# Moving image 1's last front groups between gamma's first parts, and most constants behind image 0

**Profile.** The page is one execution under the profiler, slowest core; times in us unless marked ns, Lnnn a source line. Parts: engine busy times, 40 slices in busy tenths (PEclk is TensorE's granted clock), DMA queues, the critical chain, the costliest instruction groups (busy, mean ns, idle before and its releaser), DMA issues.

```text
span 1741.7 us, 35879 instructions
## 1 busy us (share of the span) xinstructions
PE 1677.2 (96%) x14658; PEld 1215.6 (70%) x14658; DVE 1024.4 (59%) x2205; ACT 596.1 (34%) x1017; POOL 758.5 (44%) x516
## 2 busy tenths in 40 slices
PE   5788999999999999999999999999999999999995
PEld 1446777777777777777777767777777777777774
DVE  0225776457744677447755477646774478755552
ACT  1342333333243333433333333333334333332221
POOL 0003435545443544444454443454544355555555
PEclk8899999999999999999999999999999999999998
DMA  9984899888898988989898889988889777788863
GB/s 372 409 326 171 312 347 358 296 325 314 327 371 293 335 321 333 343 280 349 339 330 322 311 305 351 356 304 310 327 326 364 260 253 263 275 289 301 299 236 133
DMA packets 149580, 541.51 MB, mean 311 GB/s; under 512 B 17394, under 2 KB 17657, under 8 KB 149418
## 3 DMA queue, kind: packets, MB, share of 16 engines
q1 hardware_dynamic: 112554, 404.99, 65.1%
q0 software_dynamic: 36864, 134.23, 19.6%
HBM read 404.94 MB, written 134.22 MB: 310 GB/s over the span
## 4 chain that ended last, share of the span: by engine, by line
PE 92%; SPq 2%; ACT 2%; DMA 2%; issue 1%; DVE 1%; POOL 1%; DVEq 0%; POOLq 0%
PE ps L478 52%; PE ps L507 8%; PE ps L528 8%; PE ps L495 7%; PE ps L440 5%; PE ps L577 3%; PE ps L467 1%; PE ps L633 1%; DMA xn<-in_xn 1%; SPq L362 1%; PE ps L569 1%; PE ps L451 1%; PE ps L642 1%; SPq L388 1%; POOL res L418 1%
## 5 line engine op out<-in xcount | busy, mean ns | idle before, releaser
L418 POOL TENSOR_TENSOR res<-res,zs 128x1024 f32<-128x1024 f32 x256 | 611.5, 2389 | 894.3 <-DVE res L994 599.8
L478 PE MATMUL ps<-wrt_sb,xc 128*128 128x256 f32 x4096 | 975.5, 387 | 0.0
L478 PEld LDWEIGHTS ps<-wrt_sb,xc 128*128 128x128 f32 x4096 | 757.2, 191 | 170.6 <-issue 65.7
L994 DVE TENSOR_TENSOR res<-res,ps 128x512 f32<-128x512 f32 x512 | 317.5, 682 | 390.1 <-PE ps L528 390.1
L680 ACT ACTIVATE zs<-ps 128x512 f32<-128x512 f32 x512 | 305.5, 597 | 688.0 <-PE ps L478 686.5
L981 DVE SCALAR_TENSOR_TENSOR zs<-zs,wt,ps 128x256 f32<-128x256 f32 x1024 | 412.4, 475 | 205.5 <-PE ps L507 204.9
L421 POOL DMA_DIRECT2D out<-res x256 | 146.8, 574 | 80.8 <-POOL res L418 69.2
L528 PEld LDWEIGHTS ps<-comb_sb,turned 32*128 32x128 f32 x4096 | 126.3, 186 | 45.9 <-issue 45.1
L528 PE MATMUL ps<-comb_sb,turned 32*128 32x128 f32 x4096 | 150.8, 283 | 3.4 <-DVE res L994 2.8
L507 PE MATMUL ps<-dsb,expand_sb 8*128 8x256 f32 x2048 | 147.0, 401 | 3.5 <-issue 2.0
L680 ACT ACTIVATE dsb<-ps 128x512 f32<-128x512 f32 x144 | 86.0, 597 | 159.5 <-PE ps L495 103.6
(11 more groups left out here) (123 smaller groups left out, 662.7 us busy)
## 6 DMA issues: line engine op xcount, KB each, us to landing
xc<-in_xc SPq DMA_DIRECT2D x256, 512.0 KB, 5.2
res<-in_xm SPq DMA_DIRECT2D x256, 512.0 KB, 6.7
out<-res POOLq DMA_DIRECT2D x256, 512.0 KB, 6.9
xn<-in_xn SPq DMA_DIRECT2D x224, 512.0 KB, 8.3
res<-in_xn SPq DMA_DIRECT2D x32, 512.0 KB, 14.2
fold_sb<-in_fold SPq DMA_DIRECT2D x1, 448.0 KB
spread_m_sb<-in_spread_m SPq DMA_DIRECT2D x1, 448.0 KB
comb_sb<-in_comb SPq DMA_DIRECT2D x1, 256.0 KB
```

What stands on the lines that cost most here:

```text
L418: nc.gpsimd.tensor_tensor(v, v, zs[:, t % ZS, :, :], ALU.add).then_inc(r_add, 1)
L478: last = mm(ps[:, pair, C * i:C * (i + 1)], xc[:, t % XS, h, P * n:P * (n + 1)], wrt_sb[:, h, :], start=(h == 0), stop=(h == CH - 1))
L994: tt(rows, rows, ps[:, 2 + i, :].rearrange("p (n o) -> p n o", o=OG), ALU.add).then_inc(gam_add, 1)
```

**Timings so far.**

- time, median of 3 runs: 1744.1 us (1742.94 to 1746.6)
- time of the profiled execution: 1743.48 us, its span 1741.7 us
- TensorE (PE) busy: 1677.2 us, 96%
- VectorE (DVE) busy: 1024.4 us, 59%
- GpSimd (POOL) busy: 758.5 us, 44%
- ScalarE (ACT) busy: 596.1 us, 34%
- chain that ended last: PE 92%, of it the mix (L478) 52%
- DMA: 541.51 MB, mean 311 GB/s

**Reference program.**

```python
xf = fftshift(fft2(x, norm='ortho'), axes=(-2, -1))
mag = abs(xf).mean(axis=1)                       # per image
center = mag[:, 61:68, 61:68].reshape(B, 49)     # the 7 x 7 lowest frequencies
hid = relu(center @ w1 + b1)
params = hid @ w2 + b2                           # three numbers per image
kern = _aniso_kernels(params)                    # one 7 x 7 kernel per image, normalised
filt = conv(stacked real and imaginary parts of xf, kern)   # 7 x 7, zero padding, in frequency space
out_f = einsum('bchw,oc->bohw', filt, wr)        # 256 x 256 mix of channels
return ifft2(ifftshift(out_f), norm='ortho').real + x
```

**Patch.** Image 1's groups 2 to 4 are moved to earlier slots among the small stages; groups 5 to 7 go to slots 59 to 63, around the two first `gamma_spread` (units -2 and -1). These three use banks 0 and 1 of PSUM, which are the mix's, since gamma uses banks 2 to 5 there; so the mix of tile 4 waits for them. The third and fourth transposes of `gt` go to slots 59 and 60. In a slot, the transposes of a group now come ahead of the next group's projection. The mixes of tiles 2 and 3 move to slots 19 to 22. Eight of the constants get a semaphore of their own and are loaded behind image 0 and the first three mix tiles. Of the diff, all that acts is shown.

```diff
--- before.py
+++ after.py
@@ -103,7 +103,7 @@
 
 FIRST = dict(spec=0, freq=1, hid=3, par=5, eps=13, epst=14, tab=11, wkn=15, kn=21, kap=16,
              bt={2: 0, 6: 1, 8: 2, 10: 3}, bm={4: 0, 7: 1, 9: 2, 12: 3}, init={17: 0, 18: 1, 19: 2, 20: 3},
-             pad={23: 0, 24: 1, 25: 2, 26: 3}, gt={24: 0, 25: 1, 26: 2, 27: 3},
+             pad={23: 0, 24: 1, 26: 2, 27: 3}, gt={24: 0, 25: 1, 59: 2, 60: 3},
              total=1, mag=1, centre=2, rad=6, half=6, lam=7, expo=7, exp=8, norm=8, cmap=9,
              terms={15: [range(7)], 18: [range(7, 12)], 19: [range(12, 17)], 20: [range(17, 20), range(20, 23), range(23, 24)]})
 
@@ -115,9 +115,18 @@
 
 
 
-FIRST_RAW = {2: 0, 8: 1, 17: 2, 20: 3, 21: 4, 23: 5, 25: 6, 27: 7}
-FIRST_TURN = {12: 0, 14: 1, 18: 2, 21: 3, 22: 4, 24: 5, 26: 6, 28: 7}
-FIRST_MIX = {0: (0, 0), 1: (0, 1), 7: (1, 0), 10: (1, 1), 18: (2, 0), 19: (2, 1), 22: (3, 0), 24: (3, 1)}
+FIRST_RAW = {2: 0, 8: 1, 11: 2, 15: 3, 17: 4, 59: 5, 61: 6, 62: 7}
+FIRST_TURN = {9: 0, 12: 1, 14: 2, 16: 3, 18: 4, 60: 5, 62: 6, 63: 7}
+FIRST_BETA = {12: 0, 13: 1, 15: 2, 16: 3, 18: 4, 60: 5, 62: 6, 63: 7}
+FIRST_MIX = {0: (0, 0), 1: (0, 1), 7: (1, 0), 10: (1, 1), 19: (2, 0), 20: (2, 1), 21: (3, 0), 22: (3, 1)}
+
+APART = FG + 5
+
+
+def first_banks(k):
+
+
+    return (4 + k % 2, 2 + k % 2) if k < APART else (0, 1)
 
 
 def a_order():
@@ -308,7 +317,7 @@
         D = 6
 
         first_in = sem("first_in")
-        const_in = sem("const_in")
+        const_in, late_in = sem("const_in"), sem("late_in")
         const_set = sem("const_set")
         xn_in = [sem(f"xn_in{i}") for i in range(6)]
         pre_mm, pre_sb, pre_turn, pre_beta = sem("pre_mm"), sem("pre_sb"), sem("pre_turn"), sem("pre_beta")
@@ -331,10 +340,11 @@
         dve_step = sem("dve_step")
 
         first_consts = [(proj, tab["proj"]), (ident, tab["ident"])]
-        consts = [(waves_m, tab["waves_m"]), (gather, tab["gather"]), (freq, tab["freq"]), (trig, tab["trig"]), (grid, tab["grid"]),
-                  (corner, tab["corner"]), (fold, tab["fold"]),
-                  (spread_m, tab["spread_m"]), (expand, tab["expand"]), (comb, tab["comb"]),
-                  (wrt_sb, wrt), (wrg_sb, wrg), (w1a_sb, w1a), (w1b_sb, w1b), (b1_sb, b1), (w2_sb, w2), (b2_sb, b2)]
+        consts = [(waves_m, tab["waves_m"]), (freq, tab["freq"]), (wrg_sb, wrg), (wrt_sb, wrt), (w1a_sb, w1a), (w1b_sb, w1b),
+                  (b1_sb, b1), (w2_sb, w2), (b2_sb, b2)]
+        late_consts = [(grid, tab["grid"]), (corner, tab["corner"]), (trig, tab["trig"]), (gather, tab["gather"]),
+                       (fold, tab["fold"]), (spread_m, tab["spread_m"]), (expand, tab["expand"]), (comb, tab["comb"])]
+        LATE_READY = 16 * len(late_consts)
         CONST_READY = 16 * len(consts)
         MEMSETS = 5
 
@@ -388,6 +398,8 @@
                         sp.dma_start(dst[:], src).then_inc(const_in, 16)
             for t in range(XS):
                 load_mix(t)
+            for dst, src in late_consts:
+                sp.dma_start(dst[:], src).then_inc(late_in, 16)
             for g in range(FG):
                 load_front(1, g)
                 if g == 4:
@@ -444,21 +456,29 @@
             def first_project(b, g):
                 k = b * FG + g
                 pe.wait_ge(xn_in[front_place(b, g)], 64 * front_loads(b, g))
-                if k >= 2:
+                if k >= APART:
+                    pe.wait_ge(z_sb, 2 * EARLY)
+                    pe.wait_ge(pre_sb, k)
+                elif k >= 2:
                     pe.wait_ge(pre_sb, k - 1)
+                bank = first_banks(k)[0]
                 for a in range(2):
                     for j in range(4):
-                        last = mm(ps[32 * j:32 * j + 32, 4 + k % 2, :], proj[:, a, :],
+                        last = mm(ps[32 * j:32 * j + 32, bank, :], proj[:, a, :],
                                   places[front_place(b, g)][:, :, 2 * j + a, :], start=(a == 0), stop=(a == 1))
                 last.then_inc(pre_mm, 1)
 
             def first_turn(b, g):
                 k = b * FG + g
                 pe.wait_ge(pre_sb, k + 1)
-                if k >= 2:
+                if k >= APART:
+                    pe.wait_ge(z_sb, 2 * EARLY)
+                    pe.wait_ge(pre_beta, k)
+                elif k >= 2:
                     pe.wait_ge(pre_beta, k - 1)
+                bank = first_banks(k)[1]
                 for i in range(4):
-                    last = tr(ps[:, 2 + k % 2, P * i:P * (i + 1)], dsb[:, k % 2, P * i:P * (i + 1)], ident[:])
+                    last = tr(ps[:, bank, P * i:P * (i + 1)], dsb[:, k % 2, P * i:P * (i + 1)], ident[:])
                 last.then_inc(pre_turn, 1)
 
             def front_turn(b, g):
@@ -472,6 +492,8 @@
                     pe.wait_ge(xc_in[t % XS], 16 * (t // XS + 1))
                 if t >= 1:
                     pe.wait_ge(z_sb, 2 * t - 1 + pair)
+                if t == EARLY:
+                    pe.wait_ge(pre_beta if pair else pre_sb, 2 * FG)
                 for i in range(2):
                     n = 2 * pair + i
                     for h in range(CH):
@@ -517,7 +539,7 @@
                 if u >= 1:
                     pe.wait_ge(y_set, 8 * u)
                 if u == -GLAG:
-                    pe.wait_ge(pre_beta, 2 * FG)
+                    pe.wait_ge(pre_beta, APART)
                 pe.wait_ge(a_read, at_a["gt", b, v] + 1)
                 if gam_before(u) > 0:
                     pe.wait_ge(gam_add, gam_before(u))
@@ -534,10 +556,10 @@
                 if q < NB:
                     chain(q, s)
                 if f == 1:
+                    if s in FIRST_TURN:
+                        first_turn(f, FIRST_TURN[s])
                     if s in FIRST_RAW:
                         first_project(f, FIRST_RAW[s])
-                    if s in FIRST_TURN:
-                        first_turn(f, FIRST_TURN[s])
                     if s in FIRST_MIX:
                         mix(*FIRST_MIX[s])
                 elif f < NB:
@@ -563,6 +585,8 @@
                 if s in w["bt"]:
                     i = w["bt"][s]
                     bank_free("bt", q, i)
+                    if (q, i) == (1, 0):
+                        pe.wait_ge(pre_beta, 2 * FG)
                     for r in range(2 * i, min(2 * i + 2, NR)):
                         for h in range(CH):
                             at = P * (2 * (r % 2) + h)
@@ -602,6 +626,8 @@
                     last.then_inc(a_mm, 1)
                 if s == w["tab"]:
                     bank_free("tab", q)
+                    if q == 0:
+                        pe.wait_ge(late_in, LATE_READY)
                     pe.wait_ge(kern_set, q + 1)
                     for t in range(2):
                         mm(ps[:, A, 8 * t:8 * t + 7], trig[:, t, :], kern[0:KS, 56:63], start=True, stop=True)
@@ -696,13 +722,13 @@
                 act.wait_ge(pre_mm, k + 1)
                 if k >= 2:
                     act.wait_ge(pre_turn, k - 1)
-                copy(dsb[:, k % 2, :], ps[:, 4 + k % 2, :]).then_inc(pre_sb, 1)
+                copy(dsb[:, k % 2, :], ps[:, first_banks(k)[0], :]).then_inc(pre_sb, 1)
 
             def first_turned(b, g):
                 k = b * FG + g
                 act.wait_ge(pre_turn, k + 1)
                 copy(beta[:, :, 32 * g:32 * (g + 1)],
-                     ps[:, 2 + k % 2, :].rearrange("p (c r) -> p r c", r=16)[:, 0:2 * NR, :]).then_inc(pre_beta, 1)
+                     ps[:, first_banks(k)[1], :].rearrange("p (c r) -> p r c", r=16)[:, 0:2 * NR, :]).then_inc(pre_beta, 1)
 
             def z_rows(t, pair):
                 act.wait_ge(z_mm, 2 * t + pair + 1)
@@ -783,10 +809,10 @@
                 if q < NB:
                     chain(q, s)
                 if f == 1:
+                    if s in FIRST_BETA:
+                        first_turned(f, FIRST_BETA[s])
                     if s in FIRST_RAW:
                         first_raw(f, FIRST_RAW[s])
-                    if s in FIRST_TURN:
-                        first_turned(f, FIRST_TURN[s])
                     if s in FIRST_MIX:
                         z_rows(*FIRST_MIX[s])
                 elif f < NB:
@@ -881,6 +907,8 @@
 
             def exponents(k):
 
+                if k == 0:
+                    dve.wait_ge(late_in, LATE_READY)
                 dve.wait_ge(half_set, k + 1)
                 dve.wait_ge(lam_set, k + 1)
                 link(nc.vector.reciprocal(col(21), col(20)))
```

**Predicted.** TensorE was taken as fully busy from 150 us on, so only an earlier start of that stretch counts. 3.8 + 2.7 + 3.5 + 1 = 11 us, from 1744.1 to 1733 us, range 1727 to 1741 us.

**After the run.** Change in run time: -0.46%.

The changed kernel takes 1734.87 us (median of 7 runs, 1733.91 to 1739.57) against 1744.22 us (median of 7, 1740.9 to 1746.6). The ratio is 0.9954 with a 95% interval of 0.9943 to 0.9966, which is 8.0 us less (5.9 to 9.9 us, the distance to 1 times 1744.22). A later measurement on the chip, with runs of the kernel before beside it, gave 0.9945 (0.9925 to 0.9966).

What follows compares the result with a forecast made beforehand.

Steps and rivals of the forecast that it cites:

- That only the start of the kernel counts: From 150 us on TensorE works the whole of every stretch, so only how early that stretch begins counts; no size.
- Step 1: Load of image 0's group 6: eight constants (1.53 MB) moved behind image 0 end it 3.8 us earlier, no new wait.
- Step 2: Gamma's first parts: three of image 1's groups moved into TensorE's wait for VectorE's additions fill about 2.7 us.
- Step 3: Small stages: groups 2 to 4 fill 3.5 of some 4.6 us of gaps, plus 1 us for the clock.
- The other side: Loads released only by group 5 delay mixes of tiles 6 on; about 1749 us; slower by over 0.2%: chance 0.05.

**Why the prediction was right, and where its steps were not.**

The forecast was 1733 us from 1744.1; measured were 1734.87 us, 8.0 us less by the ratio (5.9 to 9.9) where 11 were forecast.

**That only the start of the kernel counts: right.** From 300 to 1700 us TensorE was busy 1397 of 1400 us before the change, and though the clock was not always full there (0.91 from 200 to 220 us in both kernels), from the gamma part of unit 0, the first image unit, to the end both traces take the same time (1600.77 us before, 1600.63 after). 8.5 of the 8.6 us between the two traces are won ahead of that point.

**The main cause.** Most of the gain is the moves of image 1's work to other slots of TensorE. With the moves alone, the constants where they had been, the kernel took 1735.3 us against 1744.9, ratio 0.9945; with the constants alone it took 1742.6 us, ratio 0.999 with an interval that holds 1. A fixed point just behind all that was moved, the first product with the hidden weights of image 1, comes at 158.1 us before, 155.1 with the constants alone, 152.6 with the moves alone, and 149.6 and 150.7 us in two profiles of the changed kernel. So of 8.5 us there the moves are 5.5 and the constants 3.

The larger part of the moves is that of groups 2 to 4 among the small stages. With them early, the constants moved and groups 5 to 7 back ahead of gamma's first part, the kernel took 1735.7 us, 6.9 us under the constants alone, and the intervals of the two ratios don't overlap. The groups filled gaps there, and that stretch kept its full clock: between the kernel tables and the last kernel rows the changed kernel took 24.36 us at clock 1.00 with one group more in it, the kernel before 25.16 us at 0.93; TensorE's idle time in it fell from 4.5 to 2.7 us. The other half is worth something as well: with only groups 5 to 7 late, and groups 0 to 4 and the mixes of tiles 2 and 3 put back, the kernel took 1737.5 us. So the halves stand in for one another in part, and how the gain divides between them is not shown by the times. Whether the groups, the mixes, which moved by one or two slots only, or the order of transposes and projections in a slot did it was not tried apart.

**Step 1, the constants: the step that failed.** The prediction counted 3.8 us for 1.53 MB and said "I expect no new wait". Image 0 did end earlier, by 5.6 us in fact, but the constants now lay ahead of the first load of image 1, and TensorE waited 3.50 us for that load, where it had not waited before. What was left was 2.1 us. With the constants alone the wait was 1.66 us, and 3.1 us were left at the fixed point. That the wait was the constants is shown: with them one place further back, behind that load, it was gone, and the kernel took 1732.6 us. The sum looked at one wait, where the DMA stream was full all the way (408 to 411 GB/s before the change, from the end of image 0 to the kernel tables): bytes moved out of the way of one load stand in the way of the next. Of the 5.6 us, 3.8 are the bytes by that rate. Some 0.8 us of the other 1.8 is a lower rate while the constants were in the stream (399 GB/s from 10 us to the start of the group of image 0 that had waited behind them, 407 once they were moved). Two profiles with the constants ahead of that group differ by 0.7 us themselves (it starts at 48.53 and 47.81 us); the rest is open. The Trainium skill says on its page "DMA: Bandwidth & Descriptors", section "Queues, rings and completion order", that each DMA engine takes its descriptors in ring order; the trace agrees, as the move of the constants by one place in SyncE's order removed the 3.50 us.

**Step 2, 2.7 us for the gap between gamma's first parts, to be filled by groups 5 to 7: too large.** The wait of 2.79 us for VectorE went, but the three groups had covered ScalarE's copies ahead of gamma's first part, and a wait of 1.67 us opened there once they had left. With the three groups put back the kernel took 1735.7 us, no more than the changed one can be told from, and reached the fixed point named above 0.9 to 2.0 us later. The two transposes of gt, left between gamma's parts, cut the reopened wait for VectorE to 0.86 us. So beside the rest of the change the place of these groups was worth 1 to 2 us in the traces. Without the early groups it is worth more: there the kernel took 1737.5 us with the three groups late and 1742.6 us with all groups where they had been, of which the traces show 2.2 us at the fixed point.

**Step 3, 3.5 us of filled gaps in the small stages and 1 us for the clock: right in kind, the clock too small in this execution.** With the early groups put back TensorE was idle 0.6 to 1.9 us longer ahead of unit 0, and 2.3 to 3.4 us leaving out the wait for the first load of image 1. The clock gave 2.8 us: TensorE was busy 67.49 us at a mean clock of 0.96 from the end of image 0 to unit 0, where it was busy 70.27 us at 0.92 before. Right behind gamma's second part eight matmuls had taken 3.78 us at half clock; after the change they took 1.99. Part of this repeats. Between kernel tables and kernel rows the three kernels with groups 2 to 4 late (before, the constants alone, the early groups put back) ran at 0.87 to 0.93, and the four with them early (changed, the moves alone, groups 5 to 7 back, the constants one place further) at 1.00. Over whole executions the mean clock is 0.981 before (31 runs), 0.982 with the constants alone, and 0.985 to 0.986 with either half of the moves or both. Part is luck of one execution: other stretches at half clock lay elsewhere when the same kernel was profiled again, and with the moves alone one such stretch came later and gave 2.8 us back. From the end of image 0 to the fixed point TensorE was busy 85.6 us before, 82.7 and 82.3 in the changed kernel, 83.8 and 83.3 with the moves alone and with groups 5 to 7 back, but also 83.8 with the early groups put back, and 85.4 with the constants one place further. So the early groups alone do not decide the clock of the whole start. The Trainium skill, page "TensorE: Matmul & The Clock Gate", section "HAM oscillation — how this bites in real kernels", describes short bursts of matmuls that run at half clock again and again behind waits for data. The trace agrees for waits on a load, though not for each: behind 7.64 us of waiting a group's projection took 3.64 us instead of 1.92, and behind the new wait of 3.50 us it took 1.92.

So the sum held in part by luck, because its terms missed in both directions: in the profiled executions the constants and the gap at gamma were put at 6.5 us and brought about 3; filled gaps and clock were put at 4.5 and brought 5 to 6. The clock's 2.8 us in this do not come in every execution.

**The other side**, later loads held up behind image 1's last groups, did not show: from unit 0 on the trace is no longer than before.

**What to carry to other kernels.**

When the DMA stream is full, taking bytes out of the way of one load only moves the wait to the first load behind them; ask which load that is, and put the bytes behind the last one whose data is needed sooner than theirs. Before work is pulled out of a place to fill a gap elsewhere, look at what it was covering: here three groups had been hiding ScalarE's copies, and the gap opened where they left. Fill the many small gaps of a chain of small stages first; that wins their idle time, and here that stretch kept its full clock as well (1.00 against 0.87 to 0.93).

**What was not expected of the hardware.**

TensorE fell to half clock (1.2 instead of 2.4 GHz) in a stretch of small stages without any long wait: in the kernel before, from 84.73 to 109.89 us, the longest idle time was 1.66 us and the clock's mean 0.93; with one more group in the same stretch it stayed at 1.00 in five profiles of four kernels. The longest idle time is in this line:

```profile
87.93 1.13 PE L577 MATMUL ps<-wrg_sb,raw 128*128 128x256 f32 x4 [1.66 <-DVEq L943]
```

The clock fell even where TensorE had no idle time at all. From 200 to 220 us, before and after:

```profile
200.00:220.00 20.00, 20.00 (x196) 13.26 (x194) 14.94 (x28) 5.21 (x9) 12.61 (x8) 0.91 0.79 283
```

```profile
200.00:220.00 20.00, 20.00 (x155) 15.25 (x155) 14.81 (x35) 6.76 (x11) 12.15 (x10) 0.91 0.84 305
```

A projection of one group took 1.92 us at full clock and up to 3.64 at half. Such stretches move from one execution to the next, and the spread of the times goes with them: the changed kernel's first seven runs spread over 5.7 us (1733.91 to 1739.57), and of its six later ones the fastest (1730.24 us) had a mean clock of 0.989 and the slowest (1741.27 us) 0.983. That is as much as the smaller effects in this study.
